# Filler products of 512 columns on TensorE, and GpSimd's inverse rms by single tiles

**Profile.** How to read it: one execution, slowest core, us unless ns; L and a number is a source line. 1 busy time by engine, 2 the same in 40 slices (tenths; PEclk the granted TensorE clock), 3 DMA queues, 4 the chain that set the end, 5 groups by cost and what they waited for, 6 DMA issues and landing times.

```text
span 73.4 us, 1365 instructions; the slowest of 8 cores (72.0 to 73.4 us)
## 1 busy us (share of the span) xinstructions
PE 64.8 (88%) x496; PEld 41.9 (57%) x497; DVE 44.7 (61%) x88; ACT 30.0 (41%) x52; POOL 22.8 (31%) x48
## 2 busy tenths in 40 slices
PE   2899999997999998999999999899999919958940
PEld 2799966672688384574837464644957105613530
DVE  2010379899949694377899695975824553075940
ACT  5204399893085169958770348542222000000000
POOL 5100748971003304012080400266970120400060
PEclk9999999999999999999999999999999999999999
DMA  0989989999899999999999999999999999987331
GB/s 5 141 223 293 284 266 366 351 250 346 302 340 326 353 375 335 340 326 344 326 339 366 353 335 348 339 326 348 344 375 331 304 331 375 322 262 294 118 107 36
DMA packets 4329, 21.72 MB, mean 296 GB/s; under 512 B 481, under 2 KB 994, under 8 KB 2274
## 3 DMA queue, kind: packets, MB, share of 16 engines
q1 hardware_dynamic: 4322, 21.63, 90.0%
HBM read 21.11 MB, written 0.52 MB: 295 GB/s over the span
## 4 chain that ended last, share of the span: by engine, by line
DMA 53%; PE 21%; DVE 9%; SPq 8%; issue 3%; ACT 2%; DVEq 0%
DMA chunk<-in_gen_w 53%; PE bank_g L612 7%; PE bank L562 4%; PE bank L564 3%; PE bank L563 3%; SPq L197 3%; DVE columns L472 2%; DVE quant L431 2%; ACT hid L316 2%; DVE peak L417 2%; PE bank_t L578 2%; SPq L204 2%; PE bank L589 1%; DVE last_columns L468 1%; SPq L218 1%
## 5 line engine op out<-in xcount | busy, mean ns | idle before, releaser
L191 POOL TENSOR_TENSOR w<-columns,base 128x256 f32<-128x256 f32 (+2 forms) x13 | 11.0, 852 | 39.6 <-DVE columns L472 26.7
L612 PE MATMUL bank_g<-chunk,cond_blocks 128*32 128x512 f32 (+1 forms) x128 | 16.2, 583 | 3.4 <-DMA chunk<-in_gen_w 3.4
L472 DVE STREAM_TRANSPOSE columns<-bank_g 128x512 f32<-128x512 f32 x15 | 10.7, 712 | 9.2 <-PE bank_g L612 9.0
L562 PE MATMUL bank<-up_hi,h_lo 128*128 128x512 f32 x32 | 13.3, 415 | 0.2
L564 PE MATMUL bank<-up_hi,h_hi 128*128 128x512 f32 x32 | 12.5, 392 | 0.0
L563 PE MATMUL bank<-up_lo,h_hi 128*128 128x512 f32 x32 | 12.5, 391 | 0.0
L296 ACT ACTIVATE gelu<-bank,rms 128x512 f32<-128x512 f32 x8 | 5.5, 688 | 7.9 <-PE bank L564 7.9
L562 PEld LDWEIGHTS bank<-up_hi,h_lo 128*128 128x128 f32 x32 | 6.0, 188 | 4.2 <-issue 2.5
L409 DVE TENSOR_TENSOR hid<-gelu,bank 128x512 f32<-128x512 f32 x8 | 5.5, 684 | 4.5 <-ACT gelu L296 2.6
L665 PE MATMUL bank<-dense 128*128 128x128 bf16 x60 | 6.7, 311 | 1.5 <-DVE dense L483 1.5
L612 PEld LDWEIGHTS bank_g<-chunk,cond_blocks 128*32 128x32 f32 x128 | 2.7, 108 | 8.1 <-DMA chunk<-in_gen_w 4.7
(11 more groups left out here) (82 smaller groups left out, 74.8 us busy)
## 6 DMA issues: line engine op xcount, KB each, us to landing
chunk<-in_gen_w SPq DMA_DIRECT2D x15, 1024.0 KB, 20.9
up_raw<-in_up_w SPq DMA_DIRECT2D x4, 512.0 KB, 8.7
down_raw<-in_down_w SPq DMA_DIRECT2D x1, 1024.0 KB, 19.8
shared_sb<-in_shared_rows SPq DMA_DIRECT2D x1, 512.5 KB, 16.7
x_in<-in_x_rows SPq DMA_DIRECT2D x1, 512.0 KB, 7.2
chunk<-in_gen_w SPq DMA_DIRECT2D x1, 512.0 KB, 16.1
chunk<-in_gen_w SPq DMA_DIRECT2D x2, 256.0 KB, 16.3
out<-out_sb SPq DMA_DIRECT2D x1, 256.0 KB, 2.9
```

The lines of the kernel that those rows point to most:

```text
L191: engine.tensor_tensor(w1[:, matrix, :, :, cols], made.rearrange("p n (k b) -> p b k n", k=K), shared, ALU.add).then_inc(placed, 1)
L472: dve.transpose(columns[:, q % COPIES, cols], portion_ps[q][:, cols]).then_inc(portion_turned, 1)
L562: pe.matmul(bank[:], lo, up_hi[:, piece, k, :], start=(k == 0), stop=False)
L612: last = pe.matmul(portion_ps[q][own, 0:steps * TILE], cond_blocks[:], chunk[:, slot, first:first + steps, own], start=True, stop=True, ti ...
```

**Starting point.**

| | before |
|---|---|
| time, median of 3 runs | 77.2 us (76.42 to 77.53) |
| profiled execution: time | 75.13 us |
| profiled execution: span of the slowest core | 73.4 us |
| spans of all cores | 72.0 to 73.4 us |
| TensorE busy | 64.8 us, 88% |
| VectorE busy | 44.7 us, 61% |
| ScalarE busy | 30.0 us, 41% |
| GpSimd busy | 22.8 us, 31% |
| loaded from HBM | 21.11 MB |
| chain that ended last | DMA 53%, TensorE 21%, VectorE 9% |

**Task.**

```python
scale = cond @ norm_w.T + 1.0
h = x * (scale[:, None, :] * rsqrt(mean(x * x) + 1e-6))
val, gate = split(h @ up_w.T, 2)                 # 2 x 1024
h = act_quant(val * gelu(gate))                  # 8-bit levels per token
x = x + h @ weight_quant(down_w).T               # weights -1, 0, 1
Wd_b = Wd + ((cond @ Wdd.T + bdd) * 0.1).reshape(B, 128, 256)
Wu_b = Wu + ((cond @ Wdu.T + bdu) * 0.1).reshape(B, 256, 128)
down = relu(einsum('bld,bnd->bln', x, Wd_b) + bd)
out = x + einsum('bln,bdn->bld', down, Wu_b) + bu
```

**Change tried.** All 18 filler products now have 512 columns: 4 stand before the `cond` product and 14 after it. GpSimd no longer places the three pieces of chunk 15 into `w1`. It finds the inverse rms for one tile at a time, and those who use it wait for their own tile.

```diff
-WARM = (16, 44)
+WARM = (4, 14)
...
-            def inverse_rms(pair):
-                tiles = slice(pair * PAIRS, (pair + 1) * PAIRS)
-                v, guess, sq, fix, r = (rms[:, n, tiles] for n in range(5))
-                of_tiles = lambda number: number.to_broadcast([P, PAIRS])
-                pool.wait_ge(squared, (pair + 1) * PAIRS)
+            def inverse_rms(t):
+                v, guess, sq, fix, r = (rms[:, n, t:t + 1] for n in range(5))
+                pool.wait_ge(squared, t + 1)
...
-                        pool.wait_ge(rms_steps, pair * RMS_STEPS + n)
+                        pool.wait_ge(rms_steps, t * RMS_STEPS + n)
                     pool.tensor_tensor(result, one, other, op).then_inc(rms_steps, 1)
...
-            inverse_rms(0)
-            inverse_rms(1)
+            for t in range(TILES):
+                inverse_rms(t)
...
-            for q in range(DOWN_CHUNKS, len(PORTIONS)):
+            for q in range(DOWN_CHUNKS, UNPLACED):
...
-                act.wait_ge(rms_steps, RMS_STEPS * (t // PAIRS + 1))
+                act.wait_ge(rms_steps, RMS_STEPS * (t + 1))
...
-                dve.wait_ge(rms_steps, RMS_STEPS * (t // PAIRS + 1))
+                dve.wait_ge(rms_steps, RMS_STEPS * (t + 1))
...
-            def warm(products):
-                for _ in range(products):
-                    pe.matmul(banks[0][:, 0:P], dense[:, 0:P], dense[:, 0:P], start=True, stop=True)
-
             pe.wait_ge(dense_made, 1)
-            warm(WARM[0])
+            keep_warm(WARM[0])
...
-            warm(WARM[1])
+            keep_warm(WARM[1])
```

More of the change, by code:

```diff
@@ L19 @@
 TILES = TOKENS // P
-PAIRS = 2
 K = D // P
@@ L239, in _ @@
             pool.tensor_copy(ident_b[:], ident[:]).then_inc(identity_made, 1)
-            def inverse_rms(pair):
-                tiles = slice(pair * PAIRS, (pair + 1) * PAIRS)
-                v, guess, sq, fix, r = (rms[:, n, tiles] for n in range(5))
-                of_tiles = lambda number: number.to_broadcast([P, PAIRS])
-                pool.wait_ge(squared, (pair + 1) * PAIRS)
+            def inverse_rms(t):
+                v, guess, sq, fix, r = (rms[:, n, t:t + 1] for n in range(5))
+                pool.wait_ge(squared, t + 1)
                 for n, (result, one, other, op) in enumerate((
-                        (v, meansq[:, tiles], of_tiles(eps), ALU.add), (guess, v, of_tiles(minus_half), ALU.pow),
-                        (sq, guess, guess, ALU.mult), (sq, sq, v, ALU.mult), (fix, sq, of_tiles(minus_half), ALU.mult),
-                        (fix, fix, of_tiles(one_half), ALU.add), (r, guess, fix, ALU.mult))):
+                        (v, meansq[:, t:t + 1], eps, ALU.add), (guess, v, minus_half, ALU.pow),
+                        (sq, guess, guess, ALU.mult), (sq, sq, v, ALU.mult), (fix, sq, minus_half, ALU.mult),
+                        (fix, fix, one_half, ALU.add), (r, guess, fix, ALU.mult))):
                     if n:
-                        pool.wait_ge(rms_steps, pair * RMS_STEPS + n)
+                        pool.wait_ge(rms_steps, t * RMS_STEPS + n)
                     pool.tensor_tensor(result, one, other, op).then_inc(rms_steps, 1)
```

**Outcome.** The edit cost 1.2% of the run time.

The kernel after took 76.58 us in the median of 11 runs (76.05 to 78.99), the kernel before 76.42 us in 11 runs (74.89 to 78.15). The ratio of after to before is 1.0123, 95% interval 1.0084 to 1.0161: about 1.2% slower. The ratio compares undisturbed runs alone, since a slower state of the chip lengthens some runs of either kernel; over all runs the kernel after is 0.2% above in the median and 1.5% in the lowest time. In the profiled executions the slowest core's span is 75.2 us (time 76.95 us) against 73.4 us (75.13 us).

A forecast was written before the change was run, and what follows sets the result against it. The prediction took queued weight-chunk loads to bound the kernel where the change acts. Its terms, 0 us for fillers and inverse rms and 0 to 0.1 us for dropped additions, were summed as 0 to 0.2 of 77.2 us: 77.0 us, range 76.2 to 77.9.

The forecast's parts named there:

- the sum: At the kernel's end: all terms together gain 0 to 0.2 us of 77.2, less than earlier runs differ.
- The loads bound the kernel: At the start: queued weight-chunk loads absorb x being turned at most 0.3 to 0.5 us sooner; 0 us gained.
- Fourteen wide fillers: TensorE before x: about 3.8 us at most, perhaps 3.2, against 4.79 for 44 small; free 1 to 1.5 us earlier.
- Dropping GpSimd's three additions: At 69.76 us, beside VectorE's last work: removes 1.12 us of unread results off the path, gaining 0 to 0.1 us.
- Four single tiles: GpSimd's inverse rms: about 13.2 us, ending near 23.3 us, where its first placement starts anyway; 0 us gained.
- The way to a slower time: First products: idle TensorE gets 1.2 GHz, drains the load queue, about 79.5 us; chance of over 2% slower 0.07.

**Why the prediction was wrong.**

The main cause of the outcome is none of the costs that the prediction weighed. Replacing 60 small fillers by 18 wide ones took 84 instructions out of TensorE's program, and with that the last 16 KB fetch of instructions moved from about 68 us, ahead of the last output stores, to 70.6 us and later. On five of eight cores it fell among the last stores, and those cores needed 3.1 to 3.6 us from VectorE's last result to the end where the others needed 2.1 us. The time is that of the slowest core, so one core so hit is enough. Three comparisons with the kernel before show it: the wide fillers alone, with GpSimd as before, gave a ratio of 1.0136 (1.0071 to 1.0201); the same kernel with 42 tiny products added at about 59 us, which does more work but has the instructions back, gave 0.999 (0.9943 to 1.0037); and the whole change with those tiny products gave 0.9981 (0.9924 to 1.0038), where the whole change gave 1.0123 (1.0084 to 1.0161). The medians of all runs of the first two kernels, 76.8 us in 6 runs and 75.99 us in 12, say the same.

The range forecast, 76.2 to 77.9 us around 77.0 us, held the 76.58 us, but that was luck. It was set from 77.2 us, the median of three runs of the kernel before, which took 76.42 us in eleven; as a ratio to 77.2 us its upper end is 1.009, below the 1.0123 measured. The forecast was 0 to 0.2 us gained, and the kernel became about 1% slower. The step that failed is the sum: it had no term for the fetch of instructions, and put the end of the kernel at nothing gained or lost but GpSimd's 0.1 us, where the tails of five cores were 1.0 to 1.5 us longer than those of the others. Point by point:

- **The loads bound the kernel, and a few tenths of a microsecond of TensorE at the start are absorbed: held.** With 72 small fillers, which turned x at 9.8 us in the median instead of 9.1 us, the ratio was 0.9966 (0.9913 to 1.0019). The later start was the cause that the chain of waits of the kernel after suggested first, and it fell.
- **Fourteen wide fillers take 3.2 to 3.8 us and TensorE is free 1 to 1.5 us earlier: wrong in size and sign.** They took 6.06 us on the slowest core. The price was read from the same product late in the kernel, three in 0.82 us, when TensorE ran at 2.4 GHz. At the start 512 columns took 0.427 us and 128 columns 0.107 us from start to start, which is 1.2 GHz. The 44 small fillers in 4.79 us already said so: 0.109 us for 128 columns, twice a quarter of the 0.22 us from start to start of the late wide products. The profile's row of the granted clock reads full there because, on the eight cores of the kernel before, its first entry starts only at 6.9 to 10.4 us. By columns, 60 x 128 = 7,680 became 18 x 512 = 9,216, so x had to be turned later, not 0.3 to 0.5 us sooner: at 9.7 us in the median of the cores instead of 9.1 us. The Trainium skill, "TensorE: Matmul & The Clock Gate", Part 1, gives 106.7 and 426.7 ns from start to start for 128 and 512 columns at 1.2 GHz; the trace agrees. By the evidence of the first point this step cost nothing at the end.
- **Dropping GpSimd's three additions is worth 0 to 0.1 us: not contradicted, but too small to be measured here.** The change without GpSimd's part gave 1.0136 and with it 1.0123, inside each other's intervals, which are 0.6 to 1 us wide.
- **Four single tiles take GpSimd 13.2 us: high, without consequence.** They took from 8.66 to 19.5 us, 2.7 us each where a pair took 3.3 us, and the first placement waited for VectorE as before.
- **The way to a slower time, a TensorE that stands idle ahead of x, is granted only 1.2 GHz and falls several microseconds behind, to about 79.5 us: did not happen.** TensorE was not idle ahead of x, since the fillers took longer than those before. The 79.5 us were worked out from no row.
- **The term that was missing: the number of instructions.** The sum priced engines and data, and left out that code is fetched through the same DMA engines as the output. The page of the kernel before has the four packets of 16 KB on their own queue, and the DMA view of its last microseconds would have shown where the last lies.

In the profiled executions of all eight kernels, 9 of 64 cores had the last 16 KB packet start after TensorE had issued its last product and before the end of the span; their tails, from the end of VectorE's last addition to the end of the span, are 3.1 to 4.1 us. The other 55 have 2.04 to 2.45 us. The tail grows with the time that the packet takes: 3.2 us with a packet of 1.0 us on the slowest core after, 4.0 us with one of 2.4 us in a kernel with 15 wide fillers instead of 18. The Trainium skill, "Runtime: NRT & Kernel Launch", section "Instruction fetch mechanics", says that a sequencer fetches its program in 16 KiB blocks of 256 instructions over a DMA queue of its own and that crossing a block is mostly hidden. The trace agrees on packets of 16 KB on a queue of their own. Before, they started when TensorE had issued about 256, 502, 769 and 984 of its 1053 recorded instructions (medians of the cores), which is not far from 256 apart. At the end of this kernel the fetch was not hidden and cost 1 to 2 us on a core; what the fetches in the middle cost, no run here measures.

The Trainium skill, "DMA: Bandwidth & Descriptors", section "Queues, rings and completion order", says that a DMA engine switches between queues only at whole packets. The trace agrees: on six of the nine cores one engine's share of the last stores, 9 or 18 packets, began within 0.02 us of the end of the code packet, when the other 15 shares were done. On the other three the issue of the last store itself took 1.4 to 1.5 us instead of 0.33 us, and all of its packets came after the code.

Two things stay open. What triggers a fetch is not shown. All cores run the same program, and in the kernel after seven of them had issued all of TensorE's 968 or 969 recorded instructions, or all but one, when their fourth packet started; why it started at 70.6 us on one core, at 75.1 us, after the span, on another and not at all on the eighth is open. The count of instructions alone does not give the place either: the first and third packets came after about 184 and 723 instructions, where before it was 256 and 769. And GpSimd's part alone was measured too coarsely (1.0103, 0.9945 to 1.0262) to speak of its effect by itself; that it is no part of the loss rests on the kernels that had it and lost nothing.

**What to carry to other kernels.**

After a change that adds or removes instructions, even idle fillers, look at where the instruction packets fall against the last stores, and compare the time from the last compute instruction to the end core by core. A cheap padding of an engine's program ahead of the end moved the fetch out of that stretch here; six instructions fewer still, with 15 wide fillers, left it there on three cores. Price a product by rows from the same stretch of the kernel, and by columns, since the same product took 0.427 us from start to start at the beginning and 0.22 us late.

**What the runs showed of the hardware.**

- A 16 KB fetch of instructions occupied 0.9 to 2.4 us of a DMA engine. On the nine cores where it met the last 64 KB store, SyncE's wait for that store ended 2.6 to 3.6 us after its issue, on the other 55 1.6 to 2.0 us after it. On two of them in the kernel after and one with 15 wide fillers, the issue of the last store itself took 1.4 to 1.5 us.
- A fetch at 68 to 70 us, while the last chunk or an earlier store is moving, left tails of 2.04 to 2.45 us, so it cost at most 0.4 us there, and nothing that the time shows.
- The granted clock's record begins only at 6.9 to 10.6 us of the span on the 64 cores. Until then the pace of the products, 0.107 us for 128 columns, is the only sign that TensorE runs at 1.2 GHz; where several fillers still ran at that time, their pace went to 0.056 us for 128 columns, or 0.216 us for 512, within 0.2 us of the first entry.
